# Products in strips of 32 columns and a second picked table in a DLRM tower

## What was changed

The products of one sample become one matmul of 32 stationary columns by 27 moving ones, where two samples shared one of 64 by 54; four strips of the array are used in turn, all 128 samples go in one round at the end of the tile, and VectorE transposes the results straight from PSUM. So the copies of ScalarE and VectorE between them, and the permutation of the samples, are gone. Two tables (features 26 and 24) are picked in turn, each for two tiles, with one pick in every tile from 2 to 14 and none in tiles 0 and 1. SyncE fetches rows for six tiles instead of five. The ring of gathered groups has 8 slots instead of 6. The context of all tiles is loaded at once, the tables are loaded behind the weights, the hidden layer's transposes come one group later, and in the last tile the second layer's bias is added by a matmul, with group 7 of layer 1 and layer 2 of the tile before put ahead of the products.

```diff
-    RING = 6
+    RING = 8
     SPLIT = 3
     SLOT = 32
     ROWS_Q = P // 4
-    HALVES = 2
-    ROUNDS = 4
+    QUARTERS = 4
+    ROUNDS = 1
     BLOCKS = ROWS_Q // ROUNDS
+    STEP = 32
...
-    PICKED = NF - 1
-    TABLE_AFTER = 15
-    PICK_ROWS = tables[PICKED].shape[0] // PICK_CHUNKS
-    assert PICK_ROWS * PICK_CHUNKS == tables[PICKED].shape[0] and PICK_ROWS <= P
-    picked_t = ids_rows.rearrange("(t b) -> t b", b=2 * P)
+    PICKED = [NF - 1, NF - 3]
+    PICK_ROWS = tables[PICKED[0]].shape[0] // PICK_CHUNKS
+    assert PICK_ROWS <= P and all(tables[f].shape[0] == PICK_ROWS * PICK_CHUNKS for f in PICKED)
+    PICK_FROM = 2
 
     FETCHED = NF - 2
-    FETCH_TILES = [4, 6, 9, 11, 14]
+    FETCH_TILES = [4, 6, 8, 11, 13, 15]
     FETCH_ROWS = tables[FETCHED].shape[0]
     LOADED = 32
 
-    def picks_start(t):
-        return t % 2 == 0
+    def picks(t):
+        return PICK_FROM <= t < LAST
+
+    def pick_number(t):
+        return t - PICK_FROM
+
+    def picked(t):
+        return PICKED[t % 2] % FEATS
+
+    def own_feats(t, g):
+        return [k for k in range(FEATS) if not (g == GROUPS - 1 and picks(t - 1) and k == picked(t - 1))]
 
     def gathered_feats(t, g):
-        if g < GROUPS - 1:
-            return range(FEATS)
-        return [k for k in range(FEATS) if g * FEATS + k != PICKED
+        return [k for k in own_feats(t, g) if not (g == GROUPS - 1 and picks(t) and k == picked(t))
                 and not (g * FEATS + k == FETCHED and t in FETCH_TILES)]
...
+        def product_columns(k):
+            return p_prod[:].rearrange("p b n -> p (b n)")[:, k * STEP:k * STEP + NF]
+
+        def all_products():
+            return p_prod[:].rearrange("p b (k c) -> p c (b k)", c=STEP)
...
             def load_pick_ids(t):
+
                 act.wait_ge(w_low_done, len(STAGED))
-                act.wait_ge(pick_done, t)
-                act.dma_start(pick_ids[:], picked_t[t // 2].partition_broadcast(PICK_ROWS)).then_inc(pick_ids_loaded, 16)
+                wait(act, pick_done, 2 * pick_number(t))
+                rows = ids_rows[t % 2, t * P:(t + 2) * P]
+                act.dma_start(pick_ids[:], rows.partition_broadcast(PICK_ROWS)).then_inc(pick_ids_loaded, 16)
...
-            def copy_first(t, r):
-
-                act.wait_ge(round_done, t * ROUNDS + r + 1)
-                wait(act, rows_done, 2 * t)
-                nc.scalar.activation(round_columns(r), round_products(t, r)[:, 0], ACT.Copy).then_inc(first_copied, 1)
...
-            def copy_second(t, r):
-
-                dve.wait_ge(first_copied, t * ROUNDS + r + 1)
-                for h in range(HALVES):
-                    rows = slice((2 * h + 1) * SLOT, (2 * h + 2) * SLOT)
-                    nc.vector.tensor_copy(round_columns(r)[rows], round_products(t, r)[rows, 1]).then_inc(second_copied, 1)
...
             def products_to_rows(t):
 
-                dve.wait_ge(second_copied, (t + 1) * ROUNDS * HALVES)
+                dve.wait_ge(round_done, (t + 1) * ROUNDS)
                 wait(dve, pairs_placed, t)
-                nc.vector.transpose(products[:, 0:NF - 1, :], prod[:, 1:NF, :]).then_inc(rows_done, 1)
-                nc.vector.transpose(products[:, NF - 1:WIDE, :], prod[:, 0:WRAP, :]).then_inc(rows_done, 1)
+                wait(dve, hid1_low_done, t)
+                nc.vector.transpose(products[:, 0:NF - 1, :], all_products()[:, 1:NF, :]).then_inc(rows_done, 1)
+                nc.vector.transpose(products[:, NF - 1:WIDE, :], all_products()[:, 0:WRAP, :]).then_inc(rows_done, 1)
                 dve.wait_ge(rows_done, 2 * (t + 1))
                 wait(dve, pairs_transposed, t)
                 nc.vector.tensor_copy(pairs[:, :, 0:DELTAS], diagonals(0, NF)).then_inc(pairs_placed, 1)
-                dve.wait_ge(ctx_loaded[t % 2], (t // 2 + 1) * 16)
-                nc.vector.tensor_copy(pairs[:, :, DELTAS], ctx_sb[:, t % 2, :]).then_inc(ctx_used, 1)
+                dve.wait_ge(ctx_loaded, 16)
+                nc.vector.tensor_copy(pairs[:, 0:CTX, DELTAS], ctx_sb[:, t, :]).then_inc(ctx_used, 1)
...
+                summed = p_hid2[:, 0:HID2] if t == LAST else hid2[:]
+                if t < LAST:
+                    nc.vector.tensor_tensor(hid2[:], p_hid2[:, 0:HID2], b2_rows[:], ALU.add).then_inc(bias2_done, 1)
+                    dve.wait_ge(bias2_done, t + 1)
+                nc.vector.scalar_tensor_tensor(out=hid2[:], in0=summed, scalar=0.0, in1=w3_rows[:],
                                                op0=ALU.max, op1=ALU.mult,
                                                accum_out=y[:, t:t + 1]).then_inc(y_ready, 1)
...
             def pick_rows(t, dst):
 
-                pe.wait_ge(pick_done, t + 2)
-                pe.wait_ge(w_low_done, TABLE_AFTER + len(TABLE_HALVES))
-                onehot = pick if t else pick_first
+                pe.wait_ge(pick_done, 2 * pick_number(t) + 2)
+                pe.wait_ge(w_low_done, len(STAGED))
                 for c in range(PICK_CHUNKS):
-                    nc.tensor.matmul(dst, table_high[:, c, :], onehot[:, c, :], start=c == 0, stop=False)
-                    last = nc.tensor.matmul(dst, table_low[:, c, :], onehot[:, c, :], start=False,
+                    nc.tensor.matmul(dst, table_high[t % 2][:, c, :], pick[:, c, :], start=c == 0, stop=False)
+                    last = nc.tensor.matmul(dst, table_low[t % 2][:, c, :], pick[:, c, :], start=False,
                                             stop=c == PICK_CHUNKS - 1)
                 last.then_inc(pick_used, 1)
...
+            def last_bias2(t):
+                pe.wait_ge(bias2_done, t)
+                nc.tensor.matmul(p_hid2[:, 0:HID2], identity[:], b2_rows[:], start=True, stop=False)
...
             def pair_products(t, r):
 
                 if r == 0:
                     pe.wait_ge(group_copied, (t + 1) * GROUPS)
-                if t == LAST and r == 2:
-                    pe.wait_ge(hid1_copied, LAST)
-                elif t == LAST and r == 3:
-                    pe.wait_ge(hid1_relu_done, LAST * C1)
-                else:
-                    wait(pe, second_copied, (t * ROUNDS + r - 1) * HALVES)
-                bank = last_prod_bank[r] if t == LAST else p_prod[:, r % 2, :]
-                for j in range(BLOCKS):
-                    for h in range(HALVES):
-                        b = h * 2 * ROWS_Q + 2 * (r * BLOCKS + j)
-                        x = emb[t % 2][:, b:b + 2, :]
-                        last = nc.tensor.matmul(
-                            bank[h * 2 * SLOT:(h + 1) * 2 * SLOT, j * 2 * NF:(j + 1) * 2 * NF],
-                            x.rearrange("p b f -> p (b f)"), x[:, :, 0:NF], start=True, stop=True)
+                    wait(pe, rows_done, 2 * t)
+                for k in range(r * BLOCKS, (r + 1) * BLOCKS):
+                    for q in range(QUARTERS):
+                        b = q * ROWS_Q + k
+                        last = nc.tensor.matmul(product_columns(k)[q * SLOT:(q + 1) * SLOT, :],
+                                                emb[t % 2][:, b * NF:b * NF + SLOT], emb_rows[t % 2][:, b, :],
+                                                start=True, stop=True)
                 last.then_inc(round_done, 1)
...
             def tile(t):
@@ -791,6 +753,8 @@
                 for n in SEQUENCE:
                     if (t, n) not in ORDER:
                         continue
+                    if t == 0:
+                        layer1_group(t, n)
                     ahead_t, ahead = ORDER[ORDER.index((t, n)) + 2]
                     if ahead == "pairs":
                         transpose_pairs(ahead_t - 1)
@@ -798,29 +762,26 @@
                         transpose_group(ahead_t, ahead)
                     if n == "pairs":
                         if t == 1:
-                            pe.wait_ge(w_low_done, len(STAGED))
+                            pe.wait_ge(w_low_done, CHUNKS)
                         layer1_pairs(t - 1)
-                    else:
+                    elif t > 0:
                         layer1_group(t, n)
-                    if n in (0, 1, 2) and t >= 1:
-                        pair_products(t - 1, n + 1)
+                    if n == 0 and t >= 2:
+                        transpose_hid1(t - 2)
                     if n == 3 and t >= 2:
+                        pe.wait_ge(w_low_done, len(STAGED))
                         layer2(t - 2)
                     if n == GROUPS - 1:
                         pair_products(t, 0)
-                        if t >= 1:
-                            transpose_hid1(t - 1)
...
                 layer1_group(t, 6)
+                layer1_group(t, 7)
                 transpose_group(t, 8)
+                layer2(t - 1)
                 for r in range(ROUNDS):
                     pair_products(t, r)
-                layer2(t - 1)
-                layer1_group(t, 7)
                 layer1_group(t, 8, [0])
                 last_transpose_pairs(t, [0])
                 layer1_group(t, 8, [1, 2])
```

(172 more changed lines are left out.)

75 lines of the change are left out of this document (28 added, 47 removed).

## The program it belongs to

```python
e = jnp.stack([tbl_0[ids[:, 0]], ..., tbl_26[ids[:, 26]]], axis=1)       # 2048 x 27 x 128
interactions = jnp.einsum('bfd,bgd->bfg', e, e)
z = jnp.concatenate([e.reshape(B, -1), interactions[:, TRIU_I, TRIU_J]], axis=1)
h = jnp.concatenate([z, dense_ctx], axis=1)
h = jnp.maximum(h @ W_top1 + b_top1, 0.0)      # 3823 x 512
h = jnp.maximum(h @ W_top2 + b_top2, 0.0)      # 512 x 256
y = h @ W_top3                                 # 256 x 1
```

## Where the time went without the edit

| | |
|---|---|
| median of 3 runs | 554.32 us (552.5 to 554.66) |
| the profiled execution's own time, and its span | 553.84 us, 551.9 us |
| TensorE busy | 518.4 us (94%) |
| GpSimd busy | 397.6 us (72%), 415 instructions |
| VectorE busy | 246.6 us (45%) |
| ScalarE busy | 256.3 us (46%) |
| DMA moved | 38.82 MB, 70 GB/s on average |
| largest shares of the chain that ended last | PE 68%, POOL 16%, issue 6%, DMA 6% |

### Profiler output for the unedited kernel

How to read it: one execution, slowest core, us unless ns; L and a number is a source line. 1 busy time by engine, 2 the same in 40 slices (tenths; PEclk the granted TensorE clock), 3 DMA queues, 4 the chain that set the end, 5 groups by cost and what they waited for, 6 DMA issues and landing times.

```text
span 551.9 us, 12824 instructions
## 1 busy us (share of the span) xinstructions
PE 518.4 (94%) x4337; PEld 425.9 (77%) x4337; DVE 246.6 (45%) x501; ACT 256.3 (46%) x504; POOL 397.6 (72%) x415
## 2 busy tenths in 40 slices
PE   0677999999999999999999999999999999999996
PEld 0556788888888887888778887888878887788884
DVE  3555453625355343534335352543436353362544
ACT  3664545354454535345353633545453453533542
POOL 6777777777777777777777777777777777777700
PEclk9977999999999999999999999999999999999999
DMA  7886222222222222222222222222221222222100
GB/s 177 255 244 202 56 57 62 53 55 55 66 57 52 56 55 64 56 56 55 62 58 56 53 54 65 53 53 56 55 65 52 54 54 64 53 50 54 53 11 2
DMA packets 26553, 38.82 MB, mean 70 GB/s; under 512 B 12510, under 2 KB 16078, under 8 KB 26488
## 3 DMA queue, kind: packets, MB, share of 16 engines
q0 software_dynamic: 13152, 26.96, 19.4%
q1 hardware_dynamic: 10410, 9.95, 6.1%
q10 hardware_dynamic: 2926, 1.09, 0.8%
HBM read 37.96 MB, written 0.01 MB: 69 GB/s over the span
## 4 chain that ended last, share of the span: by engine, by line
PE 68%; POOL 16%; issue 6%; DMA 6%; DVE 1%; ACT 1%; DVEq 0%; ACTq 0%
POOL gathered L331 16%; PE p_hid L712 15%; PE p_hid L714 15%; PE p_hid L713 15%; PE p_prod L784 10%; PE p_group L682 7%; DMA gathered<-tbl_dram,idx 4%; DMA w_stage<-w_dense_dram 2%; PE p_group L669 2%; PE p_group L670 2%; PE p_hid_t L749 1%; PE p_group L699 1%; DVE w_low L495 1%; ACT emb L380 0%; DMA idx<-ids_dram 0%
## 5 line engine op out<-in xcount | busy, mean ns | idle before, releaser
L331 POOL DMA_INDIRECT gathered<-tbl_dram,idx x411 | 397.3, 967 | 127.4 <-issue 120.1
L712 PE MATMUL p_hid<-w_high,emb_high 128*128 128x512 f32 x424 | 181.6, 428 | 0.0
L714 PE MATMUL p_hid<-w_high,emb_low 128*128 128x512 f32 x424 | 168.8, 398 | 0.0
L713 PE MATMUL p_hid<-w_low,emb_high 128*128 128x512 f32 x424 | 167.3, 395 | 0.0
L510 DVE TENSOR_TENSOR emb_low<-p_group,emb_high 128x384 fp32r<-128x384 f32 x144 | 79.1, 549 | 153.2 <-ACT emb L380 152.8
L365 ACT ACTIVATE emb_high<-p_group 128x384 fp32r<-128x384 f32 x144 | 69.8, 484 | 154.7 <-PE p_group L682 136.2
L380 ACT ACTIVATE emb<-p_group 128x384 f32<-128x384 f32 x144 | 123.9, 861 | 0.0
L682 PE MATMUL p_group<-identity,gathered 128*128 128x128 f32 x411 | 73.6, 286 | 24.5 <-DMA gathered<-tbl_dram,idx 24.5
L714 PEld LDWEIGHTS p_hid<-w_high,emb_low 128*128 128x128 f32 x424 | 80.6, 190 | 19.2
L713 PEld LDWEIGHTS p_hid<-w_low,emb_high 128*128 128x128 f32 x424 | 81.7, 193 | 12.7
L712 PEld LDWEIGHTS p_hid<-w_high,emb_high 128*128 128x128 f32 x424 | 81.3, 192 | 12.2
(11 more groups left out here) (86 smaller groups left out, 367.9 us busy)
## 6 DMA issues: line engine op xcount, KB each, us to landing
fetched<-tbl_dram SPq DMA_DIRECT2D x640, 0.5 KB
w_stage<-w_dense_dram SPq DMA_DIRECT2D x27, 256.0 KB, 4.0
gathered<-tbl_dram,idx POOLq DMA_INDIRECT x411
pick_ids<-ids_rows_dram ACTq DMA_DIRECT2D x7, 125.0 KB
w_stage<-w_pairs_dram SPq DMA_DIRECT2D x3, 252.0 KB
w_stage<-w_dram SPq DMA_DIRECT2D x2, 256.0 KB, 4.0
w_stage<-tbl_dram SPq DMA_DIRECT2D x2, 250.0 KB
ctx_sb<-ctx_rows_dram ACTq DMA_DIRECT2D x14, 13.5 KB
```

What stands on the lines that cost most here:

```text
L331: pool.indirect_dma_start(gathered[:, slot, k, :], None, tables[f], bass.IndirectOffsetOnAxis(ap=idx[:, t, f:f + 1], axis=0),).then_inc(gr ...
L712: nc.tensor.matmul(dst, high, w_high, start=start, stop=False)
L713: nc.tensor.matmul(dst, high, w_low, start=False, stop=False)
L714: return nc.tensor.matmul(dst, low, w_high, start=False, stop=stop)
```

## A guess before measuring

The prediction took GpSimd's gathers and TensorE's nearly gapless work as both limiting the kernel. With TensorE near even, 554 us minus 14 to 20, minus 3 for the tail, gave 535 us, range 526 to 565.

## Timing with the edit

Change in run time: +3.1%.

The changed kernel takes 571.00 us (median of 10 runs, 569.24 to 574.8) against 554.18 us before: ratio 1.0308, 95% interval 1.0279 to 1.0338, so 3% slower. Its profiled execution took 567.38 us.

A forecast was written before the change was run, and what follows sets the result against it.

The forecast's parts named there:

- Products: 3.9 us a tile: TensorE's product matmuls: at half of 29 ns each, 3.9 us a tile instead of 4.3, about 6 us less over 16 tiles.
- The price of 15 ns a matmul: TensorE's small product matmuls: if cost goes with columns loaded, the halved shape takes half of 29 ns.
- The rival named beforehand: Small product matmuls bound by instructions: 7.4 us a tile, 50 us over 16 tiles, about 585 us; slower overall given 0.23.
- GpSimd: 14 us less: GpSimd's gathers: 400 instead of 411, 11 fewer at 1.26 us each, 14 us less.
- slack that TensorE has later: TensorE's 24.5 us of waits for gathered rows, less the first of 10.3 us: only about 14 us of slack later.
- Five more picks: 9 us: TensorE's picks: 13 replace 8, about 1.8 us each, so five more cost 9 us.
- The tail: 3 us less: End of the kernel: it loses the bias addition and some waits, 2 to 4 us, counted as 3.
- The early pick gone: 3.5 us or more: TensorE: the early pick, with its 3.5 us stall, goes, saving 3.5 us or more.

## Review

### Why the prediction was wrong

The forecast was 535 us, range 526 to 565; measured were 571.0 us. **The main cause is the single round of products.** TensorE works 256 small matmuls of 32 stationary by 27 moving columns, each with a weight load, in a row, and the row is broken by pauses: one such round took 4.46 us with gaps of "issue" time in the trace, time in which TensorE waited for nothing that the profile shows. The long stops among them go with the loading of instructions, as told below. With the same matmuls in four rounds of 64, placed between other groups, they took 3.15 us in one tile and the kernel 549.8 us: 21.2 us less, and 0.9915 of the kernel before. In the traces, the pauses of over 0.1 us from one product matmul to the next of its round sum to 36 us with one round a tile and to 6 us with four.

- **Products: 3.9 us a tile, the cost going with the columns.** This step failed. A single round measured 4.46 us in one tile and 513.31 to 518.36, 5.05 us, in another. In a kernel with 13 moving columns instead of 27 from tile 1 on, a round still took 4.18 and 4.86 us, so columns do not set it. The price of 15 ns a matmul was even too high for short rounds (12 ns); what was missed are the pauses of a long row, which began behind the 92nd matmul in the first of these rounds. The rival named beforehand, a bound by instructions at 29 ns each and 585 us, pointed at the instructions but not at pauses; the mean in these two rounds was 17 and 20 ns a matmul.
- **GpSimd: 14 us less.** The gathers did fall from 411 to 400 at the same pace, (390.5 + 112.5) / 400 = 1.26 us each. But the sum took those 14 us off the end, as slack that TensorE has later, while it left TensorE's work even. That failed as well: the waits of TensorE for gathered rows before the change lay almost all at the start. The views of these waits, before 50 us and then from 119 to 505 us of the kernel before:

```profile
PE p_group L682 <- DMA gathered<-tbl_dram,idx: 20.6, 4, 10.3
```

```profile
PE p_group L682 <- DMA gathered<-tbl_dram,idx: 3.9, 5, 1.4
```

  Over most of the kernel there were 3.9 us to be won by faster gathers, not 14. In the changed kernel all 27.1 us of these waits came before 70 us. TensorE set the pace, and nearly each us of its work counted: with 14 of a pick's 16 matmuls left out, 22 us of work by the step of 0.12 us, the kernel took 550.4 us, 20.6 us less.
- **Five more picks: 9 us.** The size held. Picks in every second tile only (six fewer, 412 gathers) gave 562.6 us, 8.5 us less. It is not the main cause: with four rounds of products a tile, the fewer picks make the kernel slower, 557.3 us against 549.8 us, as TensorE then waits 47.4 us for gathered rows instead of 28.9 us.
- **The tail: 3 us less.** It grew. From the products of tile 14 to the end it went from 47.2 to 52.4 us: the last two rounds hold gaps of 2.04 and 2.18 us, and behind the last one the 512-column matmuls stepped by 0.43 us at a granted clock of 0.57. In the kernel with four rounds a tile, whose tile 14 has short rounds, the same stretch took 47.6 us: 2.0 us of the difference lie before the last tile's products and 2.8 us from their start on, where the clock stayed at 1.00 behind a stop of the same kind (2.0 us).
- **The early pick gone: 3.5 us or more.** The products of tile 0 did start 7.7 us sooner (57.80 to 50.09 us), but TensorE then waited for gathered rows, one of these waits 4.3 us; by tile 2 only 0.5 us was left.

On the fetch of instructions, the Trainium skill's page "Runtime: NRT & Kernel Launch", section "Instruction fetch mechanics", says that they come in blocks of 16 KiB, 256 instructions, and that crossing a block is mostly hidden. The trace agrees with the block: 51 packets of 16 KiB for 6457 matmuls and as many weight loads, about 50 times 256 instructions. That crossing is hidden, the traces show outside the long rounds: the kernel with four rounds a tile fetched 51 packets too and had one long stop, in its last tile. In the long rounds TensorE stood still, for 2.18 us from 547.44 us on, while such a packet ran from 547.01 to 548.25 us.

The traces tie the long stops to these packets. In the changed kernel 14 of the 16 rounds hold one stop of 0.8 to 2.4 us from one matmul's start to the next, 18.5 us in all. Each of them ended 1.2 to 1.6 us after the end of an instruction packet. In the kernel with 13 moving columns all 14 came behind the same matmuls of the program, the 230th in tile 1 and the 215th in the last tile for instance, and again 1.2 to 1.6 us after a packet's end. So half of the time in pauses belongs to instruction blocks. The cause of the other half, 64 pauses of 0.2 to 0.36 us (17.8 us in all), stays open. The last round, during which GpSimd gathered nothing, has none of them; no run tried whether the two belong together.

### What to carry to other kernels

Before small matmuls are put in one long row, count the instructions, weight loads included, and look in the trace for pauses along the row; the step read from a short round need not hold for a long one. Where they pause, try short rounds with long matmuls between them, which here won 21.2 us. And before work is moved from one engine to another, read when the waits happen: here 20.6 of 24.5 us of waits lay at the start and said nothing about who sets the pace later. Which of two balanced engines a trade helps can turn round with the next edit: fewer picks won 8.5 us with one round of products a tile and lost 7.5 us with four.

### What the runs showed of the hardware

- Product matmuls of 27 columns with a weight load of 32 columns each, in four strips of the array, followed each other every 9 ns in the first 64 of a long round, and took 12 ns each in rounds of 64, the switch to the next work counted. The Trainium skill's page "TensorE: Matmul & The Clock Gate", section "Back-to-back issue gap", gives about 25 ns for any matmul of 1 to 64 columns; these went faster, and the measurement decides.
- Fewer columns in the same row of instructions made the kernel slower, 580.8 against 571.0 us, as the granted clock fell in or behind 12 of the 16 rounds. In one of them TensorE was busy for 2.90 of 4.00 us at a clock of 1.00 (2.4 GHz); in the stretch from 1 to 5 us later the clock averaged 0.62, with 512-column steps of 0.43 us at 1.2 GHz first and of 0.23 us at 2.4 GHz then.
- The timed runs of the changed kernel show a granted clock of 0.973 to 0.985 over the run, its profiled one 0.990; that one was also 3.6 us below the median. So part of the 571.0 us is probably time at the lower clock that the profiled execution doesn't show; no run tried that. It is not the main part of the 21.2 us that four rounds a tile won: the profiled executions of these two kernels, at 0.990 and 0.994, differ by 19.8 us.
